# Token bias, square roots and first layer norm of an audio block: other engines, another order

**Trace summary.** One profiled execution on the slowest core, in us unless ns is written; L12 is line 12 of the kernel. 1 busy time (PEld: TensorE's weight loads), 2 busy tenths in 40 slices (PEclk: granted clock), 3 DMA queues, 4 the chain that ended last, 5 costly groups with the idle time before them and its releaser, 6 DMA issues.

```text
span 161.0 us, 3076 instructions
## 1 busy us (share of the span) xinstructions
PE 152.3 (95%) x1015; PEld 134.9 (84%) x1015; DVE 129.2 (80%) x349; ACT 78.2 (49%) x195; POOL 87.0 (54%) x77
## 2 busy tenths in 40 slices
PE   7999899999999899999999998999999999999970
PEld 2798689999975648889899987999999999989830
DVE  0069999979998989879977765999999999892491
ACT  2323946211035779951034314677777777831040
POOL 1163899999999783002777720056454455542050
PEclk9999999999999999999999999999999999999998
DMA  5999999985950000000199229999999994001604
GB/s 154 315 404 398 245 191 279 215 90 98 191 102 2 0 0 6 0 0 0 50 273 333 70 60 267 376 407 355 311 324 293 325 318 161 33 33 30 218 0 114
DMA packets 19697, 28.35 MB, mean 176 GB/s; under 512 B 4982, under 2 KB 14337, under 8 KB 19682
## 3 DMA queue, kind: packets, MB, share of 16 engines
q1 hardware_dynamic: 17062, 21.47, 44.0%
q0 software_dynamic: 1696, 5.52, 14.3%
q10 hardware_dynamic: 924, 1.17, 2.5%
HBM read 19.73 MB, written 5.28 MB: 155 GB/s over the span
## 4 chain that ended last, share of the span: by engine, by line
PE 43%; POOL 30%; DVE 9%; DMA 7%; issue 6%; ACT 2%; SPq 0%; DVEq 0%; POOLq 0%
PE psum L756 13%; POOL prod L360 12%; PE psum L744 12%; POOL xs_rows L499 8%; PE psum L535 4%; PE psum L524 3%; PE psum L716 3%; POOL prod L348 3%; DMA wring<-ys_rows 2%; POOL wu_l L484 2%; POOL wu_l L480 2%; DMA ys_rows<-yb,xid 2%; PE psum L731 2%; DMA xs_rows<-xT_s,slot 1%; DMA xb<-xs_rows 1%
## 5 line engine op out<-in xcount | busy, mean ns | idle before, releaser
L509 POOL DMA_INDIRECT ys_rows<-yb,xid x22 | 21.5, 978 | 26.0 <-ACT yb L1102 18.2
L1092 ACT ACTIVATE wu<-psum,wring 128x128 f32<-128x128 f32 x92 | 26.1, 372 | 9.5 <-PE psum L744 9.5
L1412 DVE SCALAR_TENSOR_TENSOR tb<-psum,wring,wu 128x128 f32<-128x128 f32 x92 | 25.9, 344 | 0.8
L756 PE MATMUL psum<-wring,tb 128*128 128x128 f32 x184 | 24.8, 278 | 0.1
L744 PE MATMUL psum<-xTb,wring 128*128 128x128 f32 x184 | 24.3, 275 | 0.0
L499 POOL DMA_INDIRECT xs_rows<-xT_s,slot x14 | 14.1, 1009 | 17.5 <-DVE slot L1343 13.6
L756 PEld LDWEIGHTS psum<-wring,tb 128*128 128x128 f32 x184 | 22.3, 191 | 0.6 <-DVE tb L1412 0.3
L744 PEld LDWEIGHTS psum<-xTb,wring 128*128 128x128 f32 x184 | 22.4, 192 | 0.5 <-issue 0.5
L627 PE MATMUL psum<-prod,ident_s 128*128 128x196 f32 (+1 forms) x120 | 21.6, 341 | 0.0
L627 PEld LDWEIGHTS psum<-prod,ident_s 128*128 128x128 f32 x120 | 21.1, 190 | 0.0
L360 POOL TENSOR_TENSOR prod<-es,vt 128x3136 f32<-128x3136 f32 x3 | 19.2, 6471 | 0.0
(11 more groups left out here) (183 smaller groups left out, 276.7 us busy)
## 6 DMA issues: line engine op xcount, KB each, us to landing
wring<-wexp SPq DMA_DIRECT2D x23, 514.0 KB, 4.9
wu<-raw POOLq DMA_DIRECT2D x2, 1536.0 KB, 12.2
raw<-wsh SPq DMA_DIRECT2D x2, 768.0 KB, 8.5
xs_rows<-zero_s SPq DMA_DIRECT2D x1, 1472.0 KB, 16.3
ys_rows<-zero_s SPq DMA_DIRECT2D x1, 896.0 KB, 26.3
xT_s<-xT SPq DMA_DIRECT2D x2, 384.0 KB, 5.5
wu<-wsh SPq DMA_DIRECT2D x1, 768.0 KB, 6.4
xb<-xs_rows SPq DMA_DIRECT2D x1, 585.0 KB, 6.5
```

Source lines behind the costliest of these rows:

```text
L509: pool.indirect_dma_start(ys_dram, bass.IndirectOffsetOnAxis(ap=xid[:, j:j + 1], axis=0), yb[:, j % NY, :], None)\
L756: ins = mm(ps[Y_BANK][:, 0:D], tb[:, j % NTT, c, :], wring[:, j % NR, W2 + c * P:W2 + (c + 1) * P], start=(c == 0), stop=(c == HC - 1))
L1092: ins = A(eb[:, j % NEB, c, :], ps[U_BANKS[j % NU]][:, c * P:(c + 1) * P], ACT.Exp, bias=wring[:, j % NR, B1 + c:B1 + c + 1])
L1412: ins = V.scalar_tensor_tensor(tb[:, j % NTT, c, :], ps[U_BANKS[j % NU]][:, c * P:(c + 1) * P], wring[:, j % NR, B1 + c:B1 + c + 1], eb[:, ...
```

**Old kernel.**

| what | us |
|---|---|
| time, median of 3 runs (lowest, highest) | 162.87 (162.75, 163.31) |
| the profiled execution, its own time | 162.84 |
| its span in the trace | 161.0 |
| busy: PE, DVE, ACT, POOL | 152.3, 129.2, 78.2, 87.0 |
| token projections start, and the seven tiles take | 5.66, 6.64 |
| copy of the queries of pair 1 (ACT L935) starts, takes | 16.32, 0.36 |
| first product on DVE (L348) starts, takes | 14.25, 3.42 |
| first exponential (ACT L978) starts, takes | 23.38, 0.37 |

**Reference program.**

```python
h = einsum('bnk,dk->bnd', patches, W) + b            # 64 x 14 tokens, k = 512, d = 128
n = (h - mean(h)) / sqrt(var(h) + 1e-5)
Q, K, V = n @ Wq.T + bq, n @ Wk.T + bk, n @ Wv.T + bv
a = softmax(Q K^T / 4) V                             # 8 heads of 16
h = h + layernorm(a @ Wo.T + bo + n) * gamma + beta
h = h + ffn(layernorm(h))                            # routed experts and a shared convolution
```

**Change tried.** The token bias becomes the first matmul of each group's sum: a row held in two parts, the rounded one in row 0 and the rest in row 32, against ones. So the bias row is loaded as 33 x 128, rounded by ScalarE, and its rest taken by VectorE before the first projection. VectorE takes its statistics from PSUM. ScalarE makes the square root of variance plus an epsilon column (memset by GpSimd), VectorE the reciprocal and, for groups 1 and 2, minus mean times it; GpSimd has no part in this layer norm. VectorE normalises group 0, ScalarE groups 1 and 2, and ScalarE copies the tokens to SBUF. TensorE projects tiles 4, 5 and 6 between the later steps of groups 0 and 1. The third group's statistics stand behind VectorE's first product. ScalarE loads the table of the square root at the start, and a small exponential behind the third group's copy loads the exponential's table. Some semaphores of single heads are merged into counting ones.

```diff
             pool.memset(zero_s[:], 0.0).then_inc(S("pool_cst"), 1)
-            pool.wait_ge(S("pool_cst"), 4)
+            pool.memset(eps_s[:], EPS).then_inc(S("pool_cst"), 1)
+            pool.wait_ge(S("pool_cst"), 5)
...
-            for k in range(len(GROUPS)):
-                inv_std(0, k)
-                if k != 1:
-                    sl = tile_range(0, k)
-                    pool.tensor_scalar(minus_mean[:, sl], mv[:, 0, sl, 0], -1.0, None, ALU.mult).then_inc(S("mean_done"), 1)
-                    pool.wait_ge(S("mean_done"), (k + 2) // 2)
-                    pool.wait_ge(S("rstd_done"), k + 1)
-                    pool.tensor_tensor(nmr[:, 0, sl], minus_mean[:, sl], rstd[:, 0, sl], ALU.mult).then_inc(S("nmr0_done"), 1)
...
                 g = [k for k, tiles in enumerate(GROUPS) if i in tiles][0]
                 col = (i - GROUPS[g][0]) * D
+                if col == 0:
+                    mm(ps[g][:, 0:len(GROUPS[g]) * D], ones_r[:], rtok_hl[:].broadcast_to([ROW_LO + 1, len(GROUPS[g]), D]),
+                       start=True, stop=False)
                 for k in range(KP):
                     a = i + k // 2
-                    ins = mm(ps[g][:, col:col + D], xT_s[:, k % 2, a], wtok_s[:, k, :], start=(k == 0), stop=(k == KP - 1))
+                    ins = mm(ps[g][:, col:col + D], xT_s[:, k % 2, a], wtok_s[:, k, :], start=False,
+                             stop=(i == GROUPS[g][-1] and k == KP - 1))
                 if i == GROUPS[g][-1]:
                     ins.then_inc(S("tok_mm"), 1)
...
             keep_going(FILL[0], XT_BANK[0])
+            pe.wait_ge(S("ones_done"), 1)
+            pe.wait_ge(S("rtok_lo"), 1)
             pe.wait_ge(S("ld_tok"), 16)
-            for i in range(NT):
+            for i in range(4):
                 tokenise(i)
-            pe.wait_ge(S("ld_ident"), 16)
-            pe.wait_ge(S("x1_act"), 2)
-            normalised(0)
-            pe.wait_ge(S("ones_done"), 1)
             pe.wait_ge(S("brow_lo"), 1)
             for n in (1, 0):
                 qk_bias(n, 0)
+            pe.wait_ge(S("ld_ident"), 16)
             pe.wait_ge(S("x1_dve"), 2)
-            normalised(1)
+            normalised(0)
+            tokenise(4)
             pe.wait_ge(S("ld_qkvo"), 16)
             pe.wait_ge(S("x1T_done"), 1)
             for n in (1, 0):
                 qk(n, 0)
+            tokenise(5)
+            pe.wait_ge(S("x1_act"), 2)
+            normalised(1)
             for n in (1, 0):
                 qk_bias(n, 1)
             pe.wait_ge(S("x1T_done"), 2)
             for n in (1, 0):
                 qk(n, 1)
+            tokenise(6)
             pe.wait_ge(S("k_done"), 1)
             values(0)
             pe.wait_ge(S("h_done"), len(GROUPS))
...
             act.dma_start(wtok_s[:], wtok).then_inc(S("ld_tok"), 16)
-            act.dma_start(rows_s[:, R_TOK:R_TOK + 1, :], rows[:, R_TOK:R_TOK + 1, :]).then_inc(S("ld_rowtok"), 16)
+            act.dma_start(rtok_s[:], rtok).then_inc(S("ld_rtok"), 16)
             act.dma_start(brow_s[:], brow).then_inc(S("ld_brow"), 16)
             act.dma_start(ident_s[:], ident).then_inc(S("ld_ident"), 16)
-            act.wait_ge(S("pool_cst"), 2)
+            act.wait_ge(S("pool_cst"), 5)
+            A(gel_s[:, 2:3], eps_s[:], ACT.Sqrt).then_inc(S("act_table"), 1)
             A(ones_r[:], ones_f[:], ACT.Copy).then_inc(S("ones_done"), 1)
+            act.wait_ge(S("ld_rtok"), 16)
+            A(rtok_hl[:], rtok_s[:], ACT.Copy).then_inc(S("rtok_hi"), 1)
             act.wait_ge(S("ld_brow"), 16)
             A(brow_hl[:], brow_s[:], ACT.Copy).then_inc(S("brow_hi"), 1)
 
             def normalise_rows(g):
 
-                act.wait_ge(S("nmr0_done"), (g + 2) // 2)
+                act.wait_ge(S("nmr0_done"), g)
                 for i in GROUPS[g]:
-                    A(x1_t[i], h_t[i], ACT.Identity, bias=nmr[:, 0, i:i + 1], scale=rstd[:, 0, i:i + 1]).then_inc(S("x1_act"), 1)
+                    A(x1_t[i], tok_ps[i], ACT.Identity, bias=nmr[:, 0, i:i + 1], scale=rstd[:, 0, i:i + 1]).then_inc(S("x1_act"), 1)
...
+            def deviation(g):
+
+                act.wait_ge(S("mv0_done"), g + 1)
+                sl = tile_range(0, g)
+                A(veps[:, 0, sl], mv[:, 0, sl, 1], ACT.Sqrt, bias=eps_s[:]).then_inc(S("std0_done"), 1)
+
+            def keep_tokens(g):
+
+                n, i0 = len(GROUPS[g]), GROUPS[g][0]
+                A(h[:, i0:i0 + n, :], tiles3(ps[g], n), ACT.Copy).then_inc(S("h_done"), 1)
+
+            deviation(0)
             copy_rows(0)
+            deviation(1)
+            act.wait_ge(S("x1_dve"), 2)
+            keep_tokens(0)
+            keys(0)
+            normalise_rows(1)
+            keep_tokens(1)
             copy_rows(1)
-            keys(0)
             keys(1)
             queries(1)
+            values(0)
+            deviation(2)
             normalise_rows(2)
-            values(0)
+            keep_tokens(2)
             copy_rows(2)
+            A(gel_s[:, 3:4], eps_s[:], ACT.Exp).then_inc(S("act_table"), 1)
             act.wait_ge(S("ld_mid"), 16)
             A(wu12[:, 1], wu12[:, 0], ACT.Copy, scale=-1.0).then_inc(S("mid_neg"), 1)
             keys(2)
...
-            dve.wait_ge(S("ld_rowtok"), 16)
-            for g, tiles in enumerate(GROUPS):
-                if g == 2:
-                    dve.wait_ge(S("rstd_done"), 2)
-                    for i in GROUPS[1]:
-                        V.tensor_scalar(x1_t[i], h_t[i], mv[:, 0, i, 0:1], rstd[:, 0, i:i + 1], ALU.subtract, ALU.mult)\
+            dve.wait_ge(S("rtok_hi"), 1)
+            low = slice(ROW_LO, ROW_LO + 1)
+            V.tensor_tensor(rtok_hl[low], rtok_s[low], rtok_hl[low], ALU.subtract).then_inc(S("rtok_lo"), 1)
+
+            def token_stats(g):
+
+                dve.wait_ge(S("tok_mm"), g + 1)
+                for i in GROUPS[g]:
+                    ins = V.bn_stats(stats[:, 0, i, :], tok_ps[i])
+                link(ins)
+                for i in GROUPS[g]:
+                    ins = V.bn_aggr(mv[:, 0, i, :], stats[:, 0, i, :])
+                ins.then_inc(S("mv0_done"), 1)
+
+            def token_inverse(g):
+
+                dve.wait_ge(S("std0_done"), g + 1)
+                sl = tile_range(0, g)
+                link(V.reciprocal(rstd[:, 0, sl], veps[:, 0, sl]))
+                dve.wait_ge(S("mv0_done"), g + 1)
+                if g:
+                    V.scalar_tensor_tensor(nmr[:, 0, sl], mv[:, 0, sl, 0], -1.0, rstd[:, 0, sl], ALU.mult, ALU.mult)\
+                        .then_inc(S("nmr0_done"), 1)
+                else:
+                    for i in GROUPS[0]:
+                        V.tensor_scalar(x1_t[i], tok_ps[i], mv[:, 0, i, 0:1], rstd[:, 0, i:i + 1], ALU.subtract, ALU.mult)\
                             .then_inc(S("x1_dve"), 1)
-                dve.wait_ge(S("tok_mm"), g + 1)
-                n, i0 = len(tiles), tiles[0]
-                ins = V.tensor_tensor(h[:, i0:i0 + n, :], tiles3(ps[g], n), bc(R_TOK).broadcast_to([P, n, D]), ALU.add)
-                ins.then_inc(S("h_done"), 1)
-                dve.wait_ge(S("h_done"), g + 1)
-                ln_stats(0, h_t, g)
+
+            for g in range(2):
+                token_stats(g)
+                token_inverse(g)
...
             product_qk(V, 0).then_inc(S("prod0"), 1)
+            token_stats(2)
+            token_inverse(2)
             score_inner(0)
             softmax_in(0)
...
+    rtok = _np.zeros((ROW_LO + 1, 1, D), _np.float32)
+    rtok[[0, ROW_LO], 0] = a["L0_tok_b"]
```

More of the change, by code:

```diff
@@ L68 @@
 XW, X_ID, X_GATE = D + 2, D, D + 1
-R_TOK, R_GAMMA, R_RC2, R_LNG, R_LNB, R_IOTA, R_PLACE = range(7)
-R_N = 7
+R_GAMMA, R_RC2, R_LNG, R_LNB, R_IOTA, R_PLACE = range(6)
+R_N = 6
 IOTA_E, IOTA_P, IOTA_B, IOTA_T = 0, 16, 32, 64
@@ L119, in conv_pieces, with build @@
     return out
-def build(nc, xT, wtok, wqkvo, wrc1, wrc2, wsh1, wsh2, wexp, b2sh, cols, rows, brow, ident, tri, upper, spare_ids, out):
+def build(nc, xT, wtok, wqkvo, wrc1, wrc2, wsh1, wsh2, wexp, b2sh, cols, rows, rtok, brow, ident, tri, upper, spare_ids, out):
     with ExitStack() as ctx:
@@ L186, in build @@
         minus_mean = sb("minus_mean", [P, NT])
+        rtok_s = sb("rtok_s", [ROW_LO + 1, 1, D])
+        rtok_hl = sb("rtok_hl", [ROW_LO + 1, 1, D], F32R)
+        eps_s = sb("eps_s", [P, 1])
         ones_f = sb("ones_f", [ROW_LO + 1, P])
@@ L220, in build @@
         xl = sb("xl", [P, N], F32R)
-        gel_s = sb("gel_s", [P, 2])
+        gel_s = sb("gel_s", [P, 4])
         yg = wring[:].rearrange("p j n -> p (j n)")[:, 0:TOP * N].rearrange("p (k i d) -> p k i d", k=TOP, d=D)
@@ L285, in build @@
         o_ps = bank_tiles((0, 1), O_TILES)
+        tok_ps = bank_tiles((0, 1, 2), GROUPS)
         h2_ps = bank_tiles(H2_BANKS, LN_GROUPS)
@@ L292, in ln_count @@
         def ln_count(n, k):
-            return n * len(GROUPS) + k + 1
+            return (n - 1) * len(LN_GROUPS) + k + 1
         def tile_range(n, k):
@@ L379, in _ @@
```

(50 more changed lines are left out.)

**Effect.** The edit cost 5.8% of the run time.

The changed kernel takes 172.95 us (median of 10 runs, 171.55 to 175.88) against 163.04 us (162.33 to 163.82) for the kernel before, a ratio of 1.0583 with a 95% interval of 1.0545 to 1.0621. The forecast was 168.1 us in a range of 165.6 to 170.4: the direction holds, the time lies 4.9 us above it. The profiled execution took 173.6 us, its span is 171.8 us, so it shows a loss of 10.8 us against the span before.

A forecast was written before the change was run, and what follows sets the result against it. No load but a chain over ScalarE, VectorE and GpSimd was taken to bound the kernel. Third-group terms delayed GpSimd's products 5 to 6 us; with a little regained, 5.2 was taken, giving 168.1 us, range 165.6 to 170.4.

The forecast's parts named there:

- the first groups gain little: Groups 0 and 1: without power, bias addition and GpSimd hops, VectorE's first product starts half to one microsecond before 14.25.
- the order of the lists puts the third group late: Third group: last tile projected only after the second query and key projection, root behind value copies; loss taken as 5.2 us.
- root, reciprocal and product cost about 0.8 us: Third group's layer norm, after ScalarE copies the values: these three small steps together take about 0.8 us.
- TensorE's steps keep their durations: Third group on TensorE: last tile 0.95 us, values 1.16 plus half for bias; bias, transposes and their copy 1.6.
- The sum as a whole: From 16.7, third-group terms put VectorE's second product near 27.7 instead of 21.85, GpSimd's products 5 to 6 us later.
- The way to the other side: Third group's chain ends before VectorE's first score sum would have; kernel ends at 161.9 us; faster by over 0.3%: 0.07.

**Why the prediction was right in direction and 4.9 us short.**

The main cause of the measured loss of 9.9 us is the third group's place: its last tile is projected behind the second projection of queries and keys, its root stands behind the copies of the values, and VectorE's product of its mean and reciprocal meets GpSimd's long product of queries and keys. With this placement alone undone the kernel took 165.02 us instead of 172.95, 2.7 us over the kernel before that was measured beside it.

- **That the first groups gain little.** VectorE's first product was to start half to one microsecond earlier than at 14.25, as the power, the bias addition and the hops through GpSimd go; it started at 13.38. The second projection of queries and keys was to end at about 16.7; it ended at 16.55. The numbers are right, the first by luck, as its reason does not hold. With the shorter way kept and all seven tiles projected first again, the first product started at 15.95; in the kernel before, group 0 was normalised at 11.63, before TensorE had ended the projections at 12.30. What brought the product forward is that TensorE projects only four tiles ahead of it. It was worth nothing, since GpSimd's product of pair 1 started at 17.08, after 16.76 before.
- **That the order of the lists puts the third group late.** The sum for this gave 5.2 us. With the reciprocal read from PSUM and TensorE kept at work through its idle stretch the changed kernel took 167.35 us, 5.0 over the kernel before beside it. From the end of the second projection of queries and keys to the second product the terms add up to 11.0 us; in that kernel it was 10.4. Right, by that kernel.
- **That root, reciprocal and product cost about 0.8 us.** This step failed. From the start of the root at 19.59 to the end of the product at 22.96 they took 3.37 us. The product reads mean and reciprocal from SBUF and stood until GpSimd's product of queries and keys ended; with the reciprocal read from PSUM it took 0.16 us and the kernel 169.94 us; started half a microsecond earlier, it took 3.86 us and ended with GpSimd all the same. In the kernel before GpSimd itself made this small product, at 15.49, ahead of its long one at 16.76. The Trainium skill states this rule in "SBUF — State Buffer", section "Who interferes with whom": a VectorE instruction with two SBUF inputs contends with a GpSimd instruction that reads SBUF. The traces agree, at 2.86 and 3.86 us against 0.16.
- **That TensorE's steps keep their durations.** This step failed too, and the sum had no term for it. The terms of the sum left TensorE idle for 3.35 us (copies of the values, root to product, normalisation, token copy) and took 1.6 us for bias, transposes and their copy; measured were an idle stretch of 5.63 us and then 24.59 to 26.95, 2.4 us. TensorE's granted clock stood at 0.50 until about 35 us, so its projections and the first score sums took longer: from VectorE's second product to its second maximum it was 9.45 us, against 6.67 in the kernel before. That put the second maximum at 39.63, 11.1 us late, where the second product was 8.3 us late. With TensorE kept at work through the idle stretch the clock stayed at 1.00, the second maximum started at 36.10 and the kernel took 169.85 us. "TensorE: Matmul & The Clock Gate" of the Trainium skill, section "What's actually happening", says that the engine's default state is the throttled one and activity releases it; the traces agree, with 0.50 after the idle stretch, 1.00 again later while TensorE worked, and 1.00 throughout where it did not idle so long.
- **The sum as a whole.** It put the second product at 27.7; it started at 30.18 in the changed kernel and at 27.60 with both costs removed. Against the kernel before measured beside each, the loss was 9.9 us as changed, 7.6 without the wait for GpSimd, 7.5 without the fall of the clock, 5.0 without both. The changed kernel was not measured again beside the last three, where the kernel before took 162.33 instead of 163.04 us, so a single gain is known to about 0.7 us: 2.3 to 3.0 for the wait, 2.4 to 3.1 for the clock.
- **The way to the other side**, that the third group's chain would end before the first score sum and the kernel gain, did not come about: VectorE stood 1.36 us for the third root and 2.86 us in the product before that sum.

Of the 2.7 us that stay with the placement undone, the traces show the parts and no run separates them. The first product starts 1.7 us later than in the kernel before: the seven tiles are projected by 13.40 instead of 12.30, with three matmuls of the bias row of 0.37 us each among them, and TensorE then waits 0.56 us for a copy that in the kernel before is covered by the bias rows of queries and keys. The load of the exponential's table and the small instruction behind it stand on the chain of waits from 21.71 to 23.20, 1.5 us, as the sum had it; VectorE stands 1.30 us for the keys behind them.

**What to carry to other kernels.**

Before a small VectorE instruction is moved, look at what GpSimd runs at the new place: two inputs in SBUF beside a long GpSimd product made a 0.16 us instruction 2.86 us long, and with one of the two in PSUM it took 0.16 us again. When a reordering leaves TensorE idle ahead of a chain that it must carry, reckon that chain at half clock, or fill the gap: here it ran at 0.50 behind idle stretches of 5.63 and 3.14 us. Where a step seems to gain from a shorter way, look whether anything waited for it: here TensorE was still busy when the longer way was done. Placing one group behind a long product hides its statistics only if the group's whole chain over the other engines still ends before the next work needs it.

**What the runs showed of the hardware that I had not expected.**

VectorE's wait for GpSimd's product is not shown as idle time of VectorE. It is part of the instruction's own duration (2.86 and 3.86 us for three elements per partition), with no releaser named, so VectorE looked busy while it waited; the end that matches another engine's end gives it away. VectorE's long products, with one input in PSUM, took 3.42 us each beside GpSimd's products, as they did alone.

With the reciprocal read from PSUM TensorE idled 3.14 us instead of 5.63, and the granted clock still stood at 0.51 between 21 and 24 us. In the changed kernel it stayed at 0.50 from 27 to 33 us though TensorE had no idle time there. The changed kernel's ten measured times spread by 4.3 us, and the granted clock of the runs goes with them: those at 0.949 to 0.951 took 173.6 to 175.9 us, those at 0.964 to 0.969 took 171.6 to 173.0. The profiled execution is one of the first kind (0.950, 173.6 us), so in the runs of the second kind the clock presumably cost less than its trace shows. With TensorE kept at work the spread of four runs was 1.4 us.
